# One of sixteen tiles of a graph layer built from columns of a resident x transposed, with the sums in a ring

## What was changed

One tile of each block from block 6 on, the last of its 16 (`COLUMN_TILE`), has no gather (in block 103 that tile has no edges). x transposed now stays in SBUF, in the half of `acc` that held the sums; for every edge of the tile the column of its source node is copied into `turned_x`, 64 columns by DVE and 64 by ACT, sixteen after each group's message operation, one block ahead of use. The address of a column is loaded into a register from a list of one row, which a DMA brings for each block. PE then multiplies `turned_x` by W_msg[:128] into the same bank as the edge product, and the bias stands in the place of the tile's gathered rows. The sums no longer have a place for every node: they live in a ring of four segments of 120 + 48 columns, the overhang of one segment is added to the next (`roll`) and the old one is cleared. The update multiplies sums and counts as they are, and DVE divides the product after the matmul, one value per node, instead of dividing 120 columns before it. The copies to `gather_idx` are gone (POOL reads `src_idx`, its loop is unrolled), and so is most of the clearing at the start.

```diff
+SEGMENTS = 4
+COLUMN_TILE = TILES - 1
+DVE_COLUMNS = 64
+ACT_COLUMNS = P - DVE_COLUMNS
+QUAD = 4
+COLUMN_BASE = 16512
...
+    SEG = NT + WINDOW
...
+        x_all = acc[:, 0, :]
+        x_bytes = acc[:, :, :].rearrange("p a n -> p (a n)").bitcast(U8)
+        spare = [0]
+        def carve(columns):
+            spare[0] += columns
+            assert spare[0] <= COLS - STAGED
+            return acc[:, 1, spare[0] - columns:spare[0]]
+        ring = carve(2 * SEGMENTS * SEG).rearrange("p (a n) -> p a n", a=2)
+        turned_x = carve(2 * P).rearrange("p (a n) -> p a n", a=2)
+        turned_at = [2 * SEGMENTS * SEG + half * P for half in range(2)]
+        column_f = carve(NB)
+        column_i = carve(P).bitcast(I32)
+        column_at = carve(2 * P).bitcast(I32).rearrange("p (a n) -> p a n", a=2)
+        places = carve(1 + GROUPS * NB).bitcast(I32)
         y_out = acc[:, 1, COLS - STAGED:COLS].rearrange("p (k n) -> p k n", k=YRING)
...
+        def register_values(eng, ap, least, most):
+            return nc.values_load_multi_w_load_instructions(
+                ap, engines=(eng,), min_val=least, max_val=most,
+                skip_runtime_bounds_check_because="the lists are made on the chip within these bounds")[1]
...
+            def column_list(b, slot):
+                sp.dma_start(column_at[0:1, slot, :], columns_dram[bass.ds(b, 1), :]).then_inc(columns_in[slot], 16)
+            def fetch(i, half, stores=True, lists=True):
 
                 b = block_of(i, half)
 
                 sp.wait_ge(z_ready, GROUPS * (b - 2) + GROUPS)
-                sp.dma_start(edge_buf[:, half, :], edgesT[b, :, :]).then_inc(edges_in[half], 16)
-                if least > 1:
+                sp.dma_start(edge_buf[:, half, :], edgesT[bass.ds(b, 1), :, :].rearrange("a p n -> p (a n)"))\
+                  .then_inc(edges_in[half], 16)
+                if stores:
 
                     sp.wait_ge(upd_step, STEPS * (b - 3))
                     node_store(sp, b - 4, half, out_stored[half])
                 node_load(sp, b - 2, half, node_in[half])
-
-            fetch(1, 0, 1)
-            fetch(1, 1, 1)
-            with sp.Fori(2, NB // 2) as i:
-                fetch(i, 0, 2)
-                fetch(i, 1, 2)
+                if lists:
+                    sp.wait_ge(dve_columns, GROUPS * (b - LISTED) + 1)
+                    sp.wait_ge(act_columns, GROUPS * (b - LISTED) + 1)
+                    column_list(b + 1, 1 - half)
...
+            def columns(i, half, s):
+                slot = 1 - half
+                each = ACT_COLUMNS // GROUPS
+                at = DVE_COLUMNS + s * each
+                values = register_values(mybir.EngineType.Activation, column_at[0:1, slot, at:at + each],
+                                         COLUMN_BASE, COLUMN_BASE + 4 * (n_nodes - 1))
+                for e, value in enumerate(values):
+                    to = turned_at[slot] + at + e + COLS
+                    ins = act.activation(x_bytes[:, 4 * to:4 * to + 4], x_bytes[:, bass.ds(value - COLUMN_BASE, 4)],
+                                         ACT.Copy)
+                ins.then_inc(act_columns, 1)
+            def relu(i, half, updates=True, ahead=False):
                 b = block_of(i, half)
+                if ahead:
+                    act.wait_ge(columns_in[1 - half], 16 * (i + half - LISTED // 2 + 1))
                 for s in range(GROUPS):
 
                     act.wait_ge(added[GROUPS * half + s], i + 1)
                     act.activation(msg[:, s, :], msg[:, s, :], ACT.Relu).then_inc(relu_done, 1)
                     if s >= 2 and updates:
                         square_root(b - LAG, s - 2)
+                    if ahead:
+                        columns(i, half, s)
...
-            zero(acc[:, 1, 0:COLS - 2 * STAGED])
             relu(0, 0, updates=False)
-
-            act.wait_ge(y_product, YGROUPS)
-            zero(acc[:, 1, COLS - 2 * STAGED:COLS - STAGED])
...
+            def gather_block(b):
 
 
                 for s in range(GROUPS):
-                    slot = GROUPS * half + s
-
-                    pool.wait_ge(y_stored[0], 16 * (YGROUPS // YRING))
-
-                    pool.wait_ge(idx_ready[slot], n)
-                    for j in range(GROUP if group is None else tiles_with_edges(group + s)):
-                        gather(y_dram, rows[:, slot, :], j, gather_idx[:, half, :], GROUP * s + j, gathered[slot])
+                    slot = GROUPS * (b % 2) + s
+                    tiles = tiles_with_edges(GROUPS * b + s)
+                    if s == GROUPS - 1:
+                        tiles = min(tiles, GROUP - 1)
+                    pool.wait_ge(added[slot], b // 2)
+                    for j in range(tiles):
+                        gather(y_dram, rows[:, slot, :], j, src_idx[:, b, :], GROUP * s + j, gathered[slot])
...
+            def edge_products(s, edges, early=None, turned=None):
 
 
                 for j in range(GROUP):
                     tile = GROUP * s + j
+                    x_cols = early_turned[early][:, j * P:(j + 1) * P] if early is not None else None
+                    if turned is not None and tile == COLUMN_TILE:
+                        x_cols = turned
                     z = zp[:, s, j * F:(j + 1) * F]
-                    last = pe.matmul(z, edges[:, tile * P:(tile + 1) * P], wm[:, 1, :], start=True, stop=early is None)
-                    if early is not None:
-                        last = pe.matmul(z, early_turned[early][:, j * P:(j + 1) * P], wm[:, 0, :], start=False, stop=True)
+                    last = pe.matmul(z, edges[:, tile * P:(tile + 1) * P], wm[:, 1, :], start=True, stop=x_cols is None)
+                    if x_cols is not None:
+                        last = pe.matmul(z, x_cols, wm[:, 0, :], start=False, stop=True)
                 return last
...
+            def update(n, parts, x_t, total, count):
+                pe.wait_ge(upd_step, STEPS * n + 1)
+                for t, (own, summed, counted) in enumerate(parts):
+                    pe.matmul(own, x_t(t), wu[:, 0, :], start=True, stop=True, skip_group_check=True)
+                    pe.matmul(summed, total(t), wu[:, 1, :], start=True, stop=True, skip_group_check=True)
+                    last = pe.matmul(counted, count(t), ident[:, 0:1], start=True, stop=True, skip_group_check=True)
                 last.then_inc(h_ready, 1)
...
+                    if turned and s == GROUPS - 1:
+                        pe.wait_ge(dve_columns, GROUPS * (b - LISTED + 1) + 1)
+                        pe.wait_ge(act_columns, GROUPS * (b - LISTED + 1) + 1)
+                    edge_products(s, edge_buf[:, half, :], early=group if early else None,
+                                  turned=turned_x[:, half, :] if turned else None).then_inc(z_ready, 1)
...
-                dve.tensor_tensor(acc[:, :, bass.ds(base, WINDOW)], acc[:, :, bass.ds(base, WINDOW)],
+                dve.tensor_tensor(ring[:, :, bass.ds(base, WINDOW)], ring[:, :, bass.ds(base, WINDOW)],
                                   sums[:, s % 2, 0:2 * WINDOW].rearrange("p (a w) -> p a w", a=2),
                                   ALU.add).then_inc(acc_done, 1)
...
-            def base_of(b, s):
-                return dve.value_load(spans[0:1, b, s:s + 1], min_val=0, max_val=n_nodes)
-
-            def update_steps(n, t0, tiles, h_bank, x_t, xb, r, done, mean, inverse, stats_sems, stats_at):
+            def bases_of(first, groups):
+                return register_values(mybir.EngineType.DVE, places[0:1, bass.ds(1 + first, groups)],
+                                       0, SEGMENTS * SEG - WINDOW)
...
+                def roll(seg, onto):
+                    return dve.tensor_tensor(ring[:, :, onto.start:onto.start + WINDOW],
+                                             ring[:, :, onto.start:onto.start + WINDOW],
+                                             ring[:, :, seg.start + NT:seg.stop], ALU.add)
                 def first():
-                    did(dve.tensor_scalar(inverse, count, 1.0, None, ALU.max))
-                    wait()
-                    did(dve.reciprocal(inverse, inverse))
-                    wait()
-                    did(dve.tensor_tensor(mean, total, inverse, ALU.mult))
+                    if not segs:
+                        did(dve.tensor_copy(sums_now[:, :, :], acc[:, :, bass.ds(at_node, NT)]))
+                    for k in range(1, len(segs)):
+                        ins = roll(segs[k - 1], segs[k])
+                        if k < len(segs) - 1:
+                            ins.then_inc(rolled, 1)
+                            dve.wait_ge(rolled, k)
+                        else:
+                            did(ins)
 
                 def second(landed, landed_at):
 
                     dve.wait_ge(landed, landed_at)
                     did(dve.tensor_tensor(xb, x_t, each_row(beta_b), ALU.add))
                     dve.wait_ge(h_ready, n + 1)
```

(174 more changed lines are left out.)

116 lines of the change are left out of this document (70 added, 46 removed).

## What the kernel has to compute

```python
msg = relu(concat([x[src], edge_attr]) @ W_msg + b_msg)
summed = segment_sum(msg, dst)
counts = segment_sum(ones, dst)
mean_msg = summed / maximum(counts, 1)
h = concat([x, mean_msg]) @ W_upd + b_upd
h = layernorm(h) * gamma + beta
out = layernorm(x + relu(h + x))
```

## The kernel as it stood

| | |
|---|---|
| median of three runs | 2125.25 us |
| span of the profiled execution | 2123.2 us |
| PE busy | 1647.4 us (78%) |
| POOL busy | 1590.3 us (75%) |
| DVE busy | 1028.5 us (48%) |
| ACT busy | 351.3 us (17%) |
| gathers of y rows by the lists of the loop | 1565, mean 956 ns busy, 477.1 us of issue before them |
| mean granted TensorE clock | 0.581 of full speed |

### One profiled run, no edit

One profiled execution on the slowest core, in us unless ns is written; L12 is line 12 of the kernel. 1 busy time (PEld: TensorE's weight loads), 2 busy tenths in 40 slices (PEclk: granted clock), 3 DMA queues, 4 the chain that ended last, 5 costly groups with the idle time before them and its releaser, 6 DMA issues.

```text
span 2123.2 us, 33701 instructions
## 1 busy us (share of the span) xinstructions
PE 1647.4 (78%) x9084; PEld 1547.0 (73%) x9084; DVE 1028.5 (48%) x3245; ACT 351.3 (17%) x639; POOL 1590.3 (75%) x1671
## 2 busy tenths in 40 slices
PE   6887878777877788678877887787777877788776
PEld 5877767767777678677776786777767776777665
DVE  4564544444544444444444454454454444444445
ACT  4321111111111111111111111111111111111111
POOL 7777777777777777777777777777777777777774
PEclk9975555565556555655565556555655556555655
DMA  9644343333333333433333333333333333343331
GB/s 298 224 143 119 102 123 118 102 119 113 109 118 104 120 118 102 122 118 102 118 109 115 119 102 122 118 102 119 118 105 118 103 120 119 102 122 115 105 118 47
DMA packets 130140, 254.25 MB, mean 120 GB/s; under 512 B 47396, under 2 KB 86548, under 8 KB 116708
## 3 DMA queue, kind: packets, MB, share of 16 engines
q1 hardware_dynamic: 75170, 141.67, 20.8%
q0 software_dynamic: 53152, 108.96, 18.9%
q10 hardware_dynamic: 1802, 3.43, 0.5%
HBM read 240.92 MB, written 13.01 MB: 120 GB/s over the span
## 4 chain that ended last, share of the span: by engine, by line
POOL 68%; issue 24%; PE 3%; DMA 2%; DVE 1%; POOLq 1%; ACT 0%; SPq 0%; DVEq 0%
POOL rows L428 68%; DMA acc<-xT 1%; PE banks L536 1%; PE banks L528 1%; PE banks L507 0%; PE banks L530 0%; DMA rows<-x_rows,first_idx 0%; POOLq L440 0%; POOLq L476 0%; DMA y_rows<-acc 0%; DVE acc L660 0%; PE banks L518 0%; DMA rows<-y_rows,gather_idx 0%; DVE dst_row L786 0%; DVE stats L770 0%
## 5 line engine op out<-in xcount | busy, mean ns | idle before, releaser
L428 POOL DMA_INDIRECT rows<-y_rows,gather_idx x1565 | 1495.6, 956 | 477.1 <-issue 477.1
L536 PE MATMUL banks<-onehot,msg 128*128 128x48 f32 x3328 | 746.7, 394 | 436.8 <-ACT msg L362 408.4
L536 PEld LDWEIGHTS banks<-onehot,msg 128*128 128x128 f32 x3328 | 689.8, 307 | 533.6 <-DVE acc L740 444.4
L528 PE MATMUL banks<-wm,edge_buf 128*128 128x128 f32 x3328 | 778.1, 407 | 0.0
L528 PEld LDWEIGHTS banks<-wm,edge_buf 128*128 128x128 f32 x3328 | 693.6, 306 | 0.0
L854 DVE TENSOR_TENSOR msg<-banks,rows 128x512 f32<-128x512 f32 x404 | 278.4, 689 | 808.2 <-DMA rows<-y_rows,gather_idx 805.2
L362 ACT ACTIVATE msg<-msg 128x512 f32<-128x512 f32 x416 | 261.8, 629 | 1446.9 <-DVE msg L854 1420.1
L540 PEld LDWEIGHTS banks<-onehot,ones 128*128 128x128 bf16 x1664 | 168.9, 155 | 0.0
L740 DVE TENSOR_TENSOR acc<-acc,banks 128x96 f32 x416 | 105.9, 255 | 119.9 <-issue 101.4
L726 DVE TENSOR_TENSOR onehot<-iota_f,dst_rel 128x192 f32<-128x192 f32 x416 | 148.8, 358 | 16.2 <-issue 14.3
L540 PE MATMUL banks<-onehot,ones 128*128 128x48 bf16 x1664 | 142.7, 215 | 0.0
(11 more groups left out here) (70 smaller groups left out, 488.4 us busy)
## 6 DMA issues: line engine op xcount, KB each, us to landing
edge_buf<-edgesT SPq DMA_DIRECT2D x104, 1024.0 KB
rows<-y_rows,gather_idx POOLq DMA_INDIRECT x1565
acc<-xT SPq DMA_DIRECT2D x25, 256.0 KB, 7.7
y_rows<-acc SPq DMA_DIRECT2D x25, 256.0 KB, 6.1
xT_buf<-xT SPq DMA_DIRECT2D x102, 60.0 KB
x_buf<-x_rows SPq DMA_DIRECT2D x102, 60.0 KB
out<-out_buf SPq DMA_DIRECT2D x102, 60.0 KB
dst_row<-dst_rows ACTq DMA_DIRECT2D x1, 832.0 KB
```

Source lines behind the costliest of these rows:

```text
L428: pool.indirect_dma_start(into[:, j * F:(j + 1) * F], None, table, bass.IndirectOffsetOnAxis(ap=indices[:, tile:tile + 1].bitcast(U32), ax ...
L528: last = pe.matmul(z, edges[:, tile * P:(tile + 1) * P], wm[:, 1, :], start=True, stop=early is None)
L536: pe.matmul(bank_sum, msg[:, s, j * F:(j + 1) * F], hot[:, j, :], start=(first and j == 0), stop=(final and j == GROUP - 1), skip_group_ch ...
```

## A guess before measuring

POOL was taken to bound the loop: 2125 us less 122 us for 97 gathers gave 2003 us, and about 20 us taken back, mainly on ACT, led to 2025 us, range 1990 to 2150 us.

## Timing with the edit

New time over old: 0.9435, so faster.

The changed kernel takes 2005.99 us, median of four runs (2002.65 to 2007.12), against 2126.49 us for the kernel before on the same chip: a ratio of 0.9435, 95% interval 0.9418 to 0.9452.

The account below looks back on a forecast made before the run.

Parts of the forecast that it names:

- the sum of 2003 us: Gather loop on POOL: 97 gathers of 1.26 us, 122 us in all, taken from 2125 us.
- all 97 gathers lie on the path, and the rest fits into 18.9 us: Blocks 6 to 102: removing one gather each saves 122 us; the other engines' work fits the shorter block.
- the 14 to 19 us forecast: DVE per block: 9.7 us busy, about 1 us less, plus 64 column copies at 5 to 10 us.
- PE, forecast at 17.4 us: PE per block: 16.5 us busy, plus one more matmul of 0.43 us and a one-column count.
- ACT is the tightest engine, at 16 to 19 us a block: ACT per block: 3.0 us busy plus 64 columns at an estimated 0.2 to 0.25 us each with register load.
- the copies take back about 20 us, through late relu: ACT in the loop: takes back about 0.2 us a block, 20 us in all, as do slower starts of relu.
- the start moves little: Start of the kernel: without most of the clearing, its time moves little.
- The rival, slower at about 2580 us: ACT: columns don't overlap, 0.34 us each with register load, 24.8 us a block; slower at all had chance 0.19.

## Review

### Why the prediction came out as it did

**The main cause.** The kernel was bound by POOL, which issues one gather after another at 1.26 us each, and the change takes 97 of 1565 away: 97 x 1.26 = 122 us. The measured gain is 120.5 us (2126.49 to 2005.99), and with the gather alone put back, while the column copies, the ring of sums and the rest of the change stayed, the kernel took 2121.1 us against 2120.65 us before. So the gain is the gather count. What else was changed nearly cancels: without the column copies the gain was 130.9 us (2120.65 to 1989.78), some 9 us more than the 122 us of the gathers. The ring of sums, the shorter update and the index copies that are gone bring these 9 us together (which of them is open), and the column copies take about 10 us. The prediction had neither; that the sum of 2003 us came so near is in part luck.

**Step: all 97 gathers lie on the path, and the rest fits into 18.9 us.** Right. The sum gave 2003 us before any allowance. In the changed kernel DVE is busy 26.92 / 2 = 13.5 us a block, with 183.4 / 97 = 1.9 us of issue before its copies and 0.9 us for a pause of 3.5 us that it makes once in four blocks: 16.3 us, inside the 14 to 19 us forecast. PE, forecast at 17.4 us, is 30.52 / 2 = 15.3 us busy. The forecast carried over PE's busy time from a stretch with a granted clock of 0.50 (1.2 GHz throughout), and in the stretch measured after it was 0.63 in the mean, between the two levels of 1.2 and 2.4 GHz. The added product was put at 0.43 us, one record of the trace; it is two records and 56.6 / 97 = 0.58 us a block.

**Step: ACT is the tightest engine, at 16 to 19 us a block.** Wrong in size and so in rank. A column was put at 0.2 to 0.25 us on ACT, from a square root that is 0.29 us busy; it costs 8.8 / 64 = 0.137 us with its register load, and ACT needs 9.4 + 2.2 = 11.6 us a block. The square root reads its bias from an operand of its own, and duration was taken nearly for spacing. The Trainium skill has both parts, in "ScalarE: Activation LUTs", section "What ACT_TABLE_LOAD costs": with immediate scale and bias an ACTIVATE takes 186 ns + 0.833 ns per element, an operand for the bias adds about 93 ns, and back-to-back ones overlap by about 93 ns. The traces agree on the copies, 190 ns for four elements and 16 of them in 1.63 us, 0.10 us apart; the square root with its bias operand takes 294 ns, where an estimate from these figures is 280 ns. DVE is the tighter engine, at 16.3 us: with all copies done twice the kernel took 2492.9 us and POOL waited 522.1 us for DVE, which was busy 1877.9 us, and ACT 1536.3 us.

**Step: the copies take back about 20 us, through late relu.** This is why the forecast was 2025 us and not 2003 us. The size was too large and the way was wrong. They take back 10 to 12 us: without any copies the ratio to the kernel before was 0.9379, with them 0.9424 and 0.9435 in two measurements. It isn't late relu: POOL's time between gathers is 447 us with and without copies, and without ACT's copies alone the ratio stayed at 0.9432. It shows in gathers that last longer, 953 ns in the mean against 948 ns over 1468 gathers, 8.3 us. The copies don't seem to lengthen the gathers that they meet: of 417 gathers that started while a column copy ran on DVE none took over 1.0 us, and the kernel with twice the copies had gathers of 947 ns. The long gathers go with another DVE operation, the one-hot matrix: 60 of the 121 gathers that started while it ran took over 1.0 us, against 28 of 88 without the copies. So the copies seem to cost their part by shifting DVE's other work onto the starts of gathers. That is read from the timelines; no run moved the one-hot operations alone. The Trainium skill, "SBUF — State Buffer", section "Who interferes with whom", says that DVE in a two-port mode, which copies can enter, and GpSimd exclude each other from a shared port for a whole instruction, whichever issues first, and that this can hold up the descriptors of GpSimd's DMAs. No trace shows in which mode these copies ran; had they been locking POOL out, twice the copies should have meant longer gathers, and the run with them shows none.

**Step: the start moves little.** Right: the first gather of the loop starts at 126.7 us against 126.4 us, though ACT's busy time in the first 60 us fell from 22.8 to 7.0 us with the clearing that is gone. The clearing had run beside other work.

**The rival, slower at about 2580 us.** It needed one-column operations on ACT that don't overlap, 0.34 us each. Measured 0.137 us; it fails by more than half. Its 0.05 us for a register load came from no row; the issue time before ACT's copies gives 215.6 / 6208 = 0.035 us.

### What to carry to other kernels

Where one engine issues back to back, price what you take from it by its own interval, and then ask of each engine that takes the work over only whether it still fits into the shorter period; what fits is nearly free. For small operations the price is the spacing of starts in a batch (0.08 to 0.10 us here), not the duration of one (0.19 us), with the batch's register loads beside it. Putting one part back shows a net: the ratio of 1.000 with the gather put back held two effects of about 10 us that cancelled, and only a run without the copies parted them. The next such step has to be priced against the second bound: one more gather a block taken away brought 1997.1 to 1919.2 us in the spans, 78 us and not 123 us, although nothing was put in its place.

### What the runs showed that was not expected

**Long gathers go with one DVE operation.** Most gathers take 0.94 to 0.95 us, and some over 1.0 us, in every kernel of this case (130 of 1565 before the change). From the timeline of the changed kernel as run again:

```profile
445.87 0.34 DVE L859 TENSOR_TENSOR onehot<-iota_f,dst_rel 128x192 f32<-128x192 f32 x1
445.92 1.12 POOL L520 DMA_INDIRECT rows<-y_rows,src_idx  x1 [0.30 <-issue]
...
447.14 1.26 DVE L1000 COPY acc<-acc 128x4 uint8 x16 [0.32 <-issue]
...
447.34 0.94 POOL L520 DMA_INDIRECT rows<-y_rows,src_idx  x1 [0.31 <-issue]
```

The first gather starts while DVE makes a one-hot matrix, from two inputs in SBUF, and takes 1.12 us; the second starts in the midst of 16 column copies and takes 0.94 us. Over the whole kernel 60 of 121 gathers of the first kind took over 1.0 us and none of 417 of the second. Before the change it was 90 of 167 of the first kind, without the copies 28 of 88, and with the copies twice 16 of 50, and none of 787 of the second kind. In the other runs with column copies at most 5 of some 400 gathers of the second kind were long. The changed kernel has 45 long gathers more than the one without copies (83 and 38), and 60 - 28 = 32 more of the first kind. This is a coincidence in the traces and not an experiment.

**DVE pauses at each turn of its loop.** The loop is unrolled to four blocks, and DVE pauses between one turn and the next: 3.3 to 4.0 us before the first operation of the turn, every 75.8 us in the changed kernel, and the same without the copies (3.4 to 3.7 us). In the kernel before, with a loop of two blocks, DVE has no issue wait over 0.5 us between 400 and 900 us. The 23 pauses between 24 turns are 81 us of DVE time, hidden under POOL here; with one gather less again the pause lies beside the waits of PE and ACT. By the pages' counts a turn holds some 360 DVE operations in the changed kernel (9280 over 103 blocks), some 120 without the copies and some 60 in the kernel before, register loads and waits not counted. The queue that brings instructions (packets, MB, share of the DMA engines) is busier too: for the kernel before, for the changed kernel, and for the changed kernel from 892.5 to 896.1 us alone, a pause of DVE:

```profile
q14 instruction: 9, 0.07, 0.0%
```

```profile
q14 instruction: 280, 2.29, 0.4%
```

```profile
q14 instruction: 4, 0.03, 3.3%
```

Each of the 23 pauses has 3 to 5 such packets, 88 of the 280 in 4% of the time. So instructions are loaded while DVE pauses; that it pauses for them was not tested. The Trainium skill, "Advanced Engine Details and Errata", puts a compare-and-branch at about 108 ns (section "Control Flow Timing") and gives the instruction cache two lines of 256 instructions each (section "ISA Cache"); a loop body that doesn't fit and is fetched anew at each turn would agree with these packets, but no run changed the size of the loop alone.

The same kernel, in ratio to the kernel before beside it, came out at 0.9435 on one chip and 0.9424 on another; the median gather was 947 ns on the first and 944 or 945 ns on the others. A difference of a few microseconds between kernels measured on different chips isn't read from times alone.
